# Eight copies of the keys of experts 0 and 1, one threshold for each partition, in the top-k search of an expert-choice layer

### Which function is being tuned?

```python
x = x + attention(layernorm(x), ctx_1024, ctx_1024)      # Wq, Wk, Wv and their biases
h = layernorm(x).reshape(4096, 256)
S = sigmoid(h @ Wg).T                                    # 8 experts x 4096 tokens
G, I = top_k(S, 1024)                                    # per expert
hid = gelu(einsum('ekh,ehf->ekf', h[I], W1) + b1, exact)
out = (einsum('ekf,efh->ekh', hid, W2) + b2) * G[..., None]
return x + zeros_like(h).at[I].add(out)
```

### Which lines change?

The logits of experts 0 and 1 are repeated eight times and transposed, so that partition 8t+j holds 256 keys of one expert and compares them with the threshold of its own digit j (`own` holds its factor). One `compare` is 256 elements with a running count (`accum_out`) in place of 224 without one; `fold` is one matmul whose weights are those counts in place of four matmuls that add 0/1 marks; `digit` reads the folded counts without a reduction ahead of it. The repeated logits are made on ScalarE (`repeat_logits`, and on VectorE for the last four tiles, `repeated`), transposed on TensorE (`own_keys`) and turned into keys on ScalarE (`own_gates`). Only two rounds of expert 1 stand inside expert 0's (`Q1 = 2`), the others behind its list; ScalarE does six rounds of the common search (`SLOW = 6`), and VectorE does the seventh inside expert 1's rounds 6 to 9. Three `awake` fillers of 2 matmuls stand where there were four of 4, 3, 4 and 2.

```diff
-    FOLD = 4
-    Q1 = 4
-    SLOW = 7
+    Q1 = 2
+    LO1_UP = 256.0
+    LO1_MASK, LO1_EXP = (1 << LO1_BITS) - 1, (127 + 23 - LO1_BITS) << 23
+    SLOW = 6
+    MID = SLOW + 1
...
+            def repeat_logits(t0, t1):
+
+                act.wait_ge(s["l_ev"], t1 // TP)
+                for e in range(FIRST):
+                    act.activation(logit_own[:, e, t0:t1], logit[:, t0:t1, e:e + 1].broadcast_to([P, t1 - t0, 8]), ACT.Copy).then_inc(s["rep_s"], 1)
+
+            def own_gates(e, h):
+
+                act.wait_ge(s["key_tr"], h + 1)
+                act.activation(key_own[:, e, h * P:(h + 1) * P], own_at[e][:, h * P:(h + 1) * P], ACT.Sigmoid,
+                               scale=1.0 / (XS * AS)).then_inc(s["key_ev"], 1)
...
+                        repeat_logits(0, NT // 2)
+                    else:
+                        own_gates(0, 0)
...
-            act.wait_ge(s["l_ev"], NP)
-            act.activation(gate[:, :, 0:FIRST], logit[:, :, 0:FIRST], ACT.Sigmoid, scale=1.0 / (XS * AS)).then_inc(s["gate_r"], 1)
-            act.activation(gate[:, :, FIRST:E], logit[:, :, FIRST:E], ACT.Sigmoid, scale=1.0 / (XS * AS)).then_inc(s["gate_r"], 1)
-            act.wait_ge(s["key_tr"], 1)
+            repeat_logits(NT // 2, NT - TP)
+            own_gates(0, 1)
+            act.wait_ge(s["l_ev"], NP + 1)
+            act.activation(gate[:], logit[:], ACT.Sigmoid, scale=1.0 / (XS * AS)).then_inc(s["gate_r"], 1)
+            act.wait_ge(s["key_tr"], 3)
             act.activation(keyT[:], A_[:, 0, 0:2 * P].rearrange("p (a b) -> p a b", a=2), ACT.Sigmoid, scale=1.0 / (XS * AS)).then_inc(s["key_ev"], 1)
+            act.wait_ge(s["key_tr"], 4)
+            act.activation(key_own[:, 1], own_at[1], ACT.Sigmoid, scale=1.0 / (XS * AS)).then_inc(s["key_ev"], 1)
             apply_ln2(LAST + 1)
             act.wait_ge(s["kint_s"], 1)
-            act.activation(khi[:], kint[:, 0].rearrange("p (a b) -> p a b", a=2), ACT.Copy).then_inc(s["khi_s"], 1)
-            act.wait_ge(s["khi_s"], 1)
-            act.wait_ge(s["const3"], 3)
+            act.wait_ge(s["const3"], 2)
...
+                def repeated(e, src):
+
+                    dve.scalar_tensor_tensor(logit_own[:, e, NT - TP:NT], src.rearrange("p (t e) -> p t e", e=E)[:, :, e:e + 1].broadcast_to([P, TP, 8]), AS,
+                                             rstd2L[:, 1].unsqueeze(2).broadcast_to([P, TP, 8]), ALU.mult, ALU.mult).then_inc(s["l_ev"], 1)
...
+            def high(e, count, h0=0, h1=2):
+
+                dve.wait_ge(s["key_ev"], count)
+                dve.tensor_scalar(khi_own[:, e, h0 * P:h1 * P], bits_own[:, e, h0 * P:h1 * P], LO1_BITS, None,
+                                  ALU.logical_shift_right).then_inc(s["own_s"], 1)
+
+            def low(e):
+
+                dve.tensor_scalar(klo_own[:].bitcast(I32)[:, e], bits_own[:, e], LO1_MASK, LO1_EXP,
+                                  ALU.bitwise_and, ALU.bitwise_or).then_inc(s["own_s"], 1)
+
             def compare(e, r):
 
-                keys = khi01 if r < HI1 else krel01
-                dve.scalar_tensor_tensor(cmp7[:, e], keys[:, e].unsqueeze(1).broadcast_to([P, 7, NT]), gain7[:, e, r + r // HI1, 7:8],
-                                         apart7[:, r, 0:7].unsqueeze(2).broadcast_to([P, 7, NT]),
-                                         ALU.subtract, ALU.is_ge).then_inc(CMP[e], 1)
+                keys = khi_own if r < HI1 else krel_own
+                dve.scalar_tensor_tensor(junk_own[:, e], keys[:, e], gain7[:, e, r + r // HI1, 7:8],
+                                         apart_own[:, r:r + 1].broadcast_to([P, 2 * P]),
+                                         ALU.subtract, ALU.is_ge, accum_out=cnt_own[:, e:e + 1]).then_inc(CMP[e], 1)
 
             def digit(e, r):
 
                 b = r + r // HI1
                 dve.wait_ge(FOLDED[e], r + 1)
                 folded = A_[:, 1] if e and r < Q1 else B_[:, 0]
-                dve.tensor_reduce(cnt7[:, e, 0:7], folded[:, 0:7 * NT // FOLD].rearrange("p (j t) -> p j t", j=7), AX.X, ALU.add).then_inc(THR[e], 1)
-                dve.wait_ge(THR[e], 2 * r + 1)
-                dve.scalar_tensor_tensor(passed7[:, e], cnt7[:, e], float(K), gain7[:, e, b], ALU.is_ge, ALU.mult,
+                dve.scalar_tensor_tensor(passed7[:, e], folded[:, 0:8], float(K), gain7[:, e, b], ALU.is_ge, ALU.mult,
                                          accum_out=gain7[:, e, b + 1, 7:8]).then_inc(THR[e], 1)
-                dve.wait_ge(THR[e], 2 * r + 2)
+                dve.wait_ge(THR[e], r + 1)
 
             def relative(e):
 
-                dve.wait_ge(s["k01_s"], 4)
-                dve.scalar_tensor_tensor(krel01[:, e], khi01[:, e], gain7[:, e, HI1, 7:8], klo01[:, e], ALU.subtract, ALU.add).then_inc(s["k01_s"], 1)
-                dve.wait_ge(s["k01_s"], 5 + 4 * e)
+                dve.wait_ge(s["own_s"], 6 if e else 4)
+                dve.scalar_tensor_tensor(krel_own[:, e], khi_own[:, e], gain7[:, e, HI1, 7:8], klo_own[:, e],
+                                         ALU.subtract, ALU.add).then_inc(s["own_s"], 1)
+                dve.wait_ge(s["own_s"], 7 if e else 5)
+
+            def relative_rows(e):
+
+                dve.wait_ge(s["k01_s"], 2 + 4 * e)
+                dve.scalar_tensor_tensor(krel01[:, e], khi01[:, e], gain7[:, e, HI1, 7:8], klo01[:, e],
+                                         ALU.subtract, ALU.add).then_inc(s["k01_s"], 1)
 
             def selected(e):
 
                 kth = gain7[:, e, R1 + 1, 7:8].broadcast_to([P, NT])
+                dve.wait_ge(s["k01_s"], 3 + 4 * e)
                 dve.tensor_tensor(above01[:, e, 0], krel01[:, e], kth, ALU.is_gt).then_inc(s["k01_s"], 1)
                 dve.tensor_tensor(above01[:, e, 1], krel01[:, e], kth, ALU.is_equal).then_inc(s["k01_s"], 1)
-                dve.wait_ge(s["k01_s"], 7 + 4 * e)
+                dve.wait_ge(s["k01_s"], 5 + 4 * e)
                 dve.tensor_tensor_scan(upto01[:, e].rearrange("p a t -> p (a t)"), reset[:].rearrange("p a t -> p (a t)"),
                                        above01[:, e].rearrange("p a t -> p (a t)"), 0.0, ALU.mult, ALU.add).then_inc(s["k01_s"], 1)
-                dve.wait_ge(s["k01_s"], 8 + 4 * e)
+                dve.wait_ge(s["k01_s"], 6 + 4 * e)
 
             def while_folding(r):
 
                 if r == 0:
-                    dve.wait_ge(s["key_ev"], 1)
+                    dve.wait_ge(s["key_ev"], 3)
                     dve.tensor_scalar(kint[:, 0], bits, LO_BITS, None, ALU.logical_shift_right).then_inc(s["kint_s"], 1)
+                elif r == 1:
+                    high(1, 4)
                 elif r == 2:
-                    dve.tensor_scalar(kint01[:, 1], bits01, (1 << LO1_BITS) - 1, None, ALU.bitwise_and).then_inc(s["k01_s"], 1)
+                    low(0)
+                elif r == 3:
+                    dve.wait_ge(s["own_s"], 3)
+                    compare(1, 0)
+                elif r == 4:
+                    dve.wait_ge(s["gate_r"], 1)
+                    dve.tensor_scalar(khi01[:], bits01, LO1_BITS, None, ALU.logical_shift_right).then_inc(s["k01_s"], 1)
+                elif r == 5:
+                    digit(1, 0)
+                elif r == 6:
+                    compare(1, 1)
+                elif r == 7:
+                    digit(1, 1)
+                    dve.tensor_scalar(klo01[:].bitcast(I32), bits01, LO1_MASK, LO1_EXP, ALU.bitwise_and, ALU.bitwise_or).then_inc(s["k01_s"], 1)
+                elif r == 8:
+                    relative_rows(0)
                     dve.tensor_scalar(kint[:, 1], bits, (1 << LO_BITS) - 1, None, ALU.bitwise_and).then_inc(s["kint_s"], 1)
-                    dve.wait_ge(s["k01_s"], 3)
-                    dve.tensor_scalar(klo01[:], kint01[:, 1], 1.0 / (1 << LO1_BITS), None, ALU.mult).then_inc(s["k01_s"], 1)
-                elif r == 1:
-                    compare(1, 0)
-                elif r == 3:
-                    digit(1, 0)
-                elif r % 2 == 0:
-                    compare(1, r // 2 - 1)
-                else:
-                    digit(1, r // 2 - 1)
-
-            dve.wait_ge(s["const3"], 3)
-            dve.wait_ge(s["gate_r"], 1)
-            dve.tensor_scalar(kint01[:, 0], bits01, LO1_BITS, None, ALU.logical_shift_right).then_inc(s["k01_s"], 1)
-            dve.wait_ge(s["k01_s"], 1)
-            dve.tensor_copy(khi01[:], kint01[:, 0]).then_inc(s["k01_s"], 1)
-            dve.wait_ge(s["k01_s"], 2)
+
+            dve.wait_ge(s["const3"], 2)
+            high(0, 1, 0, 1)
+            high(0, 2, 1, 2)
+            dve.wait_ge(s["own_s"], 2)
...
-            relative(1)
             for r in range(Q1 + 1, R1):
+                if r == HI1:
+                    relative(1)
                 compare(1, r)
-                if r == R1 - 2:
+                if r == HI1 - 1:
+                    low(1)
+                elif r == HI1:
+                    relative_rows(1)
+                elif r == 6:
```

(157 more changed lines are left out.)

### What did one profiled run look like?

One profiled execution on the slowest core, in us unless ns is written; L12 is line 12 of the kernel. 1 busy time (PEld: TensorE's weight loads), 2 busy tenths in 40 slices (PEclk: granted clock), 3 DMA queues, 4 the chain that ended last, 5 costly groups with the idle time before them and its releaser, 6 DMA issues.

```text
span 509.3 us, 10801 instructions
## 1 busy us (share of the span) xinstructions
PE 477.3 (94%) x3832; PEld 344.9 (68%) x3833; DVE 334.3 (66%) x769; ACT 320.1 (63%) x621; POOL 288.1 (57%) x393
## 2 busy tenths in 40 slices
PE   7899999999358899999999999999999999999995
PEld 6688888878236467548747846854874784685584
DVE  6788999978886878675485475457548547535621
ACT  3777778866786861693496288269439618736920
POOL 2758999996324176456536726735653672674044
PEclk9999999999558999999999999999999999999999
DMA  7730776566903668349727817834872771773034
GB/s 233 236 104 1 228 187 166 126 190 180 260 13 86 198 114 175 47 148 133 138 66 173 155 21 201 173 40 147 140 128 66 175 155 21 194 101 39 2 33 50
DMA packets 91946, 64.21 MB, mean 126 GB/s; under 512 B 53060, under 2 KB 87816, under 8 KB 91912
## 3 DMA queue, kind: packets, MB, share of 16 engines
q1 hardware_dynamic: 78992, 46.41, 33.5%
q0 software_dynamic: 12288, 17.05, 21.7%
q10 hardware_dynamic: 632, 0.31, 0.2%
HBM read 35.83 MB, written 16.91 MB: 104 GB/s over the span
## 4 chain that ended last, share of the span: by engine, by line
PE 84%; DVE 7%; ACT 4%; issue 2%; POOL 1%; another core or an unknown queue 0%; POOLq 0%; DVEq 0%; ACTq 0%
PE bank L1288 77%; PE bank L1295 3%; DVE cmp L961 1%; PE bank L1308 1%; DVE junk L1029 1%; ACT asign L675 1%; PE bank L1593 1%; DVE xres L1207 1%; ACT xres L697 1%; PE bank L1521 1%; ACT g L696 1%; DVE passed L972 1%; PE bank L1315 1%; DVE cnt L970 1%; ACT g L716 0%
## 5 line engine op out<-in xcount | busy, mean ns | idle before, releaser
L1288 PE MATMUL bank<-w2h,xres 128*128 128x256 f16 x1024 | 169.4, 273 | 0.0
L1288 PE MATMUL bank<-exT,w1h 128*128 128x512 f16 (+2 forms) x552 | 154.2, 364 | 1.0 <-issue 0.9
L1288 PE MATMUL bank<-w2l,xres 128*128 128x256 f16 x512 | 139.6, 273 | 0.1
L525 POOL DMA_INDIRECT out<-yo,ids_s x64 | 100.5, 1571 | 49.4 <-ACT yo L736 27.6
L1207 DVE TENSOR_TENSOR xres<-g,xres 128x512 f16<-128x512 f32 x122 | 83.7, 690 | 56.1 <-ACT xres L720 43.7
L1288 PEld LDWEIGHTS bank<-w2h,xres 128*128 128x128 f16 x1024 | 99.9, 98 | 12.4
L736 ACT ACTIVATE yo<-yt,ge 128x256 f32<-128x256 f32 x63 | 32.0, 508 | 115.3 <-DVE yt L1235 92.7
L1288 PE MATMUL bank<-exT,w1l 128*128 128x512 f16 (+2 forms) x276 | 99.9, 364 | 0.4 <-issue 0.4
L716 ACT ACTIVATE g<-bank,b1e 128x512 f32<-128x512 f32 x122 | 84.1, 689 | 18.6 <-PE bank L1288 8.7
L1288 PEld LDWEIGHTS bank<-exT,w1h 128*128 128x128 f16 x552 | 52.2, 98 | 57.1 <-issue 1.6
L720 ACT ACTIVATE xres<-bank,b1e 128x512 f16<-128x512 f32 x122 | 83.4, 684 | 0.0
(11 more groups left out here) (252 smaller groups left out, 790.0 us busy)
## 6 DMA issues: line engine op xcount, KB each, us to landing
w2r<-in_L_ffn_W SPq DMA_DIRECT2D x8, 1024.0 KB
w1r<-in_L_ffn_W SPq DMA_DIRECT2D x8, 1024.0 KB
xres<-in_x SPq DMA_DIRECT2D x8, 512.0 KB, 5.9
out<-xres SPq DMA_DIRECT2D x4, 1024.0 KB, 7.2
ctx<-in_ctx SPq DMA_DIRECT2D x7, 512.0 KB, 4.9
rows_d<-xrow SPq DMA_DIRECT2D x7, 512.0 KB, 3.5
b_bc<-in_L_ffn_b SPq DMA_DIRECT2D x8, 128.0 KB, 3.8
ex<-rows_d,ids POOLq DMA_INDIRECT x64
```

What stands on the lines that cost most here:

```text
L525: pool.indirect_dma_start(out=rows_out, out_offset=bass.IndirectOffsetOnAxis(ap=ids_s[:, t:t + 1], axis=0), in_=yo[:, t, :], in_offset=Non ...
L1288: last = pe.matmul(out, lhs(a, c), rhs(b, c), start=i == 0, stop=i == len(terms) - 1)
```

### How fast was the old version?

| | before |
|---|---|
| median of 3 runs | 507.62 us (507.53 to 508.17) |
| the profiled execution | 511.01 us, span 509.3 us |
| PE / DVE / ACT / POOL busy | 94% / 66% / 63% / 57% of the span |
| search of expert 0, first compare to last digit | 127.38 to 143.39 us |
| expert 0's list of row numbers read | 149.38 us |
| search of expert 1 done | 156.53 us |
| granted clock of TensorE from 130 to 155 us | 0.50 |

### What was predicted before the run?

Between 127 and 157 us the two searches, not TensorE's work, bound the kernel. Expert 0's 2.9 us gain, expert 1's 8.8 us in place of 7.1 and 0.2 us for ScalarE gave 0.8 us earlier: 506.8 us, 505.4 to 508.1.

### Faster or slower?

The edit hardly moved the run time (-0.44%).

The kernel after takes 505.65 us (505.19 to 506.49), the kernel before 507.65 us (507.25 to 508.17): ratio 0.9956, 95% interval 0.9946 to 0.9966. It is 2.0 us faster. The profiled execution of after took 505.88 us, its span 504.0 us. The execution of before whose rows stand above took 3.4 us more than that kernel's median, with idle time from 158 us on that its profile cannot name; up to expert 1's search it is like the others, and for later stretches a second trace of the kernel before is used (508.06 us).

What follows compares the result with a forecast made beforehand.

Steps and rivals of the forecast that it cites:

- A round of about 1.1 us, expert 0's search in 13.1 us, 2.9 us less: Expert 0's search: a late round falls from 1.41 to about 1.1 us, and the search ends some 2.9 us earlier.
- The list of expert 0 is not shortened, 6.0 us: Behind expert 0's search: its list still takes 6.0 us, so the row numbers come near 146.5 us.
- Seven rounds behind the list, 8.8 us, and 0.2 us lost to ScalarE's rounds: Expert 1 behind expert 0's list: seven rounds take 8.8 us, before five took 7.1; 0.2 us off for ScalarE's rounds.
- the strongest way to the other side: One ScalarE round holds the list or round 5 by most of its 2.9 us: a loss near 508.9 us; slower 0.16.
- The sum: 0.8 us earlier: Whole kernel: expert 1's search ends near 155.5 us, and all terms together give 0.8 us earlier, 506.8 us.
- The end waits for expert 1's ranks, ahead of the last early matmuls: Waits leave the search with expert 1's last digit at 156.53 us, since its ranks precede the last early matmuls on TensorE.

### Why was the prediction right, and which term was off?

The change makes the kernel 2.0 us faster (505.65 against 507.65 us), and the main cause is the shorter round of the two searches: 0.99 us from compare to compare in place of 1.41. With only the reduction put back between fold and digit a round took 1.19 us and the kernel 508.71 us, 3.1 us more than after and 0.16% more than before. With only the ScalarE round moved to VectorE, and keys and compares as before, it took 1.0003 times the time before (0.9994 to 1.0013): that part alone gives nothing. The forecast was 506.8 us, with a range from 505.4 to 508.1; the measured time lies 0.25 us inside its lower end, and two errors of opposite sign stand in it.

- *A round of about 1.1 us, expert 0's search in 13.1 us, 2.9 us less.* The direction held, the size is the term that was off: it took 11.82 us in place of 16.01, 4.2 us less. I had set 0.38 us between the compare's count and the digit, of which 0.10 us, for loading weights that exist only then, came from no row; the trace has 0.28 us, no more than for a count with fixed weights. Ten rounds are 1.1 us shorter by that; what comes besides the rounds was near, 1.9 us for the 2.1 I had allowed.
- *The list of expert 0 is not shortened, 6.0 us.* Right: 5.79 us.
- *Seven rounds behind the list, 8.8 us, and 0.2 us lost to ScalarE's rounds.* They took 9.28 us in spite of the shorter round, 0.28 more than forecast. ScalarE's six rounds, 2.9 us each, held three of them: two of the digits and a compare of the common search waited 0.85, 0.53 and 0.30 us, and these three rounds together were 1.5 us longer than rounds of 0.99. With the counts of ScalarE's rounds standing earlier in TensorE's order the kernel took 504.08 us, 1.6 us less. What I named as the strongest way to the other side, a ScalarE round that misses its place and holds the list or round 5 by most of its 2.9 us, was there at half its size and spread over three rounds of expert 1, and the shorter round paid for it.
- *The sum: 0.8 us earlier.* Its own terms make more: 13.1, 6.0, 8.8 and 0.2 us are 28.1 us from the first compare to the end of expert 1's search, 1.05 us less than the 29.15 before, since 155.28 us was put as "near 155.5" and the 0.2 us taken off after that. The search took 26.89 us: 1.3 us less than set for expert 0, 0.2 less for the list, 0.3 more for expert 1's rounds, 1.2 us less in all. That is 2.3 us less than in the first trace of the kernel before and 2.1 us less than in the second, and the time fell by 2.0.
- *The end waits for expert 1's ranks, ahead of the last early matmuls (the first ones of expert 0).* Half right. The end does wait for expert 1's search, but by two ways. The prediction saw the one by the early matmuls and GELUs, in the one execution of the kernel before that had unexplained idle time on it. The other goes by the gathered rows: the transposition of their third block stands behind the fold of expert 1's last round, the last four gathers wait for it, and in a second trace of the kernel before TensorE waited 1.53 us at 171 us for these rows. With that one wait of the gathers removed from the kernel before, and the search as long as ever, the kernel took 1.0 us less. In the kernel after the two ways end together: at 168.53 us TensorE goes on to these rows without a gap, its weight load had waited 0.34 us for them, and the chain of waits runs through the early matmuls and the GELUs. From the moment at which TensorE starts on these rows the rest takes 336.8 to 337.4 us in seven traces (the kernel before, the kernel after and five variants), so this start tells the time; only the execution with the idle time has 339.3.
- *The clock.* The prediction has no term for it. After the change the granted clock stays at 0.50, its lower level, until about 159.1 us (0.72 is the mean from 158 to 160), some 2.5 us longer than before (0.71 is the mean from 156 to 157), and the first GELU starts only 0.95 us earlier (158.39 against 159.34) although the search ends 2.3 us earlier (155.03 against 157.32). This took nothing from the total: with 20 filler matmuls in place of 6 the clock rose 2.4 us earlier, the first GELU came 0.7 us earlier, TensorE waited 0.59 us for the gathered rows, and the time was 506.15 us, no better than after. What an earlier clock gives where these rows also come earlier, no run shows.

### What carries over to other kernels?

Where a serial loop of compare, count and decide crosses engines, look first for instructions to take out of the loop: a reduction of 0.2 us in 17 rounds was worth 3.1 us. A count of one number for each partition can go into a matmul as its weights, and the result lands already summed. And look for what stands behind a wait in an engine's program order: here counts placed behind later folds left ScalarE idle for 1.0 to 1.5 us each, and moving them was worth 1.6 us; gathers that waited for a transposition behind a fold cost 1.0 us in the kernel before. Where two ways lead to the same start, shortening one may give nothing: after the change the GELUs came 0.7 us earlier by the fillers, and the time did not fall.

### What did the runs show of the hardware?

While GpSimd works, VectorE's compares of two operands in SBUF are longer. Two lines of VectorE and one of GpSimd in the trace after:

```profile
130.20 0.77 DVE L1009 SCALAR_TENSOR_TENSOR junk_own<-khi_own,gain,apart_own 128x256 bf16<-128x256 int32 x1
...
136.38 0.48 DVE L1009 SCALAR_TENSOR_TENSOR junk_own<-khi_own,gain,apart_own 128x256 bf16<-128x256 int32 x1
```

```profile
130.01 0.67 POOL L437 TENSOR_TENSOR xrow<-xn,xrow 128x256 f16<-128x256 f32 x1
```

A compare of the same form takes 0.77 us beside a GpSimd operation and 0.48 us after GpSimd is done (at 134.60 us), and the rounds in that stretch take up to 1.43 us (131.48 to 132.91, with a compare of expert 1 inside). The Trainium skill, page "SBUF — State Buffer", section "Who interferes with whom", says that a VectorE instruction with two inputs in SBUF contends with a GpSimd instruction that reads SBUF; the compare has two such inputs, and the trace agrees in kind. My 13.1 us for ten rounds of 1.1 held 2.1 us for everything besides and did not name this; no run here takes GpSimd's work away, so its share was not measured alone.

A small matmul between two steps of one engine left that engine idle for 0.28 us, at a granted clock of 0.50, both where its weights had just been written (VectorE's count to its digit, 139.75 us in the trace after) and where its weights are fixed and only the moving operand is new (ScalarE's marks to its next sum, 144.34 us).
